# A two-layer transformer block whose activations come in by indexed gathers and leave by indexed scatters of GpSimd

**Profiler page.** One profiled execution on the slowest core, in us unless ns is written; L12 is line 12 of the kernel. 1 busy time (PEld: TensorE's weight loads), 2 busy tenths in 40 slices (PEclk: granted clock), 3 DMA queues, 4 the chain that ended last, 5 costly groups with the idle time before them and its releaser, 6 DMA issues.

```text
span 1100.5 us, 20839 instructions
## 1 busy us (share of the span) xinstructions
PE 1022.9 (93%) x5928; PEld 761.1 (69%) x5928; DVE 850.6 (77%) x1862; ACT 575.4 (52%) x967; POOL 613.4 (56%) x698
## 2 busy tenths in 40 slices
PE   4676589999999999799999999999999999999998
PEld 3454367777777776467777777777777777777775
DVE  5886668888888888777877778779679679678654
ACT  0442246666565665545555555564555555565444
POOL 5546446556556556465555555555565555555554
PEclk9987789999999999789999999999999999999999
DMA  5015011111111111000000000000000000000000
GB/s 159 15 46 186 1 29 30 27 27 27 29 29 29 26 27 28 1 1 1 1 11 0 0 10 0 10 0 0 11 0 0 11 0 0 11 0 0 10 1 10
DMA packets 23322, 22.21 MB, mean 20 GB/s; under 512 B 4832, under 2 KB 21344, under 8 KB 23008
## 3 DMA queue, kind: packets, MB, share of 16 engines
q1 hardware_dynamic: 23264, 21.62, 6.7%
HBM read 11.12 MB, written 2.10 MB: 12 GB/s over the span
## 4 chain that ended last, share of the span: by engine, by line
PE 83%; DVE 8%; issue 3%; POOL 3%; ACT 1%; DVEq 1%; DMA 1%; SPq 0%; POOLq 0%; ACTq 0%
PE PS L662 8%; PE PS L663 8%; PE PS L664 8%; PE PB L1045 6%; PE PB L1046 6%; PE PB L1048 6%; PE PT L1032 5%; PE PS L841 3%; PE PT L662 3%; PE PT L864 3%; PE PT L663 3%; PE PT L664 3%; PE PB L879 3%; PE PT L866 2%; PE PA L662 2%
## 5 line engine op out<-in xcount | busy, mean ns | idle before, releaser
L604 ACT ACTIVATE BUF<-PS 128x512 f32<-128x512 f32 x264 | 157.4, 596 | 203.7 <-PE PS L664 202.9
L1482 DVE TENSOR_TENSOR BUF<-BUF,PT 128x512 f32<-128x512 f32 x256 | 176.0, 687 | 15.9 <-DVE BUF L1476 3.4
L441 POOL TENSOR_TENSOR WL<-BUF,WH 128x512 fp32r<-128x512 f32 x88 | 115.5, 1312 | 106.8 <-ACT WH L611 106.8
L441 POOL TENSOR_TENSOR HID<-BUF,HID 128x512 fp32r<-128x512 f32 x88 | 113.8, 1293 | 92.0 <-ACT HID L611 91.7
L662 PE MATMUL PS<-YHI,GUH 128*128 (+1 forms) x400 | 159.5, 399 | 0.6 <-DVE X L1287 0.6
L663 PE MATMUL PS<-YLO,GUH 128*128 (+1 forms) x400 | 158.4, 396 | 0.0
L664 PE MATMUL PS<-YHI,GUL 128*128 (+1 forms) x400 | 157.2, 393 | 0.0
L441 POOL TENSOR_TENSOR PRX<-BUF,PRX 128x512 fp32r<-128x512 f32 x88 | 113.8, 1293 | 72.7 <-ACT PRX L611 72.5
L1476 DVE TENSOR_TENSOR BUF<-BUF,PS 128x512 f32<-128x512 f32 x128 | 87.8, 686 | 81.6 <-PE PS L664 48.0
L1262 DVE TENSOR_REDUCE MX<-PS 128x2 f32<-128x512 f32 (+1 forms) x192 | 128.4, 687 | 8.5 <-PE PS L830 5.2
L1476 DVE TENSOR_TENSOR BUF<-BUF,PT 128x512 f32<-128x512 f32 x128 | 87.3, 682 | 41.9 <-PE PT L664 41.8
(11 more groups left out here) (277 smaller groups left out, 2558.0 us busy)
## 6 DMA issues: line engine op xcount, KB each, us to landing
YLO<-YHI SPq DMA_DIRECT2D x256, 32.0 KB, 1.8
BUF<-gu SPq DMA_DIRECT2D x11, 384.0 KB, 3.2
WD<-wd SPq DMA_DIRECT2D x1, 2112.0 KB, 10.1
X<-x SPq DMA_DIRECT2D x4, 512.0 KB, 5.8
out<-X SPq DMA_DIRECT2D x8, 256.0 KB, 2.3
SEL<-cf SPq DMA_DIRECT2D x1, 1056.0 KB, 5.5
W<-small SPq DMA_DIRECT2D x1, 960.0 KB, 7.8
CF<-cf SPq DMA_DIRECT2D x1, 361.0 KB, 7.1
```

Of the source, the lines that this page charges most:

```text
L441: g.tensor_tensor(PRL[u % 3], PRF[u % 3], PRH[u % 3], ALU.subtract).then_inc(e_lo, 1)
L604: s.activation(SIL[u % 2], EG[u % 2], ACT.Silu).then_inc(e_silu, 1)
L1482: v.tensor_tensor(PRF[u % 3], SIL[u % 2], EC[u % 2] if u < PAIRS else EU[u % 2], ALU.mult).then_inc(e_prod, 1)
```

**Starting point.**

| | us |
|---|---|
| median of 2 runs | 1100.27 (1097.89 to 1102.64) |
| span of the profiled execution | 1100.5 |
| TensorE matmuls, busy | 1022.9 (93%) |
| DVE, busy | 850.6 (77%) |
| GpSimd (POOL), busy | 613.4 (56%) |
| ScalarE, busy | 575.4 (52%) |
| chain that ended last, TensorE's share | 83% |

**Reference program.**

```python
# layer 0, attention: one head, softmax over an axis of length 1, so the values are summed over the sequence
attention = jax.nn.softmax(attn_logits, axis=1)
values = jnp.einsum('bhqk,bhkd->bhqd', attention, v)
# layer 0, feed-forward: a recurrence over the 16 sequences, then a read-out
def step(c, xt):
    ft = jax.nn.sigmoid(xt @ wf.T + c @ uf.T + bf)
    it = jax.nn.sigmoid(xt @ wi.T + c @ ui.T + bi)
    gt = jnp.tanh(xt @ wc.T + c @ uc.T + bc)
    return ft * c + it * gt, None
h = jnp.tanh(jnp.einsum('tbi,oi->tbo', x, wo) + c_final @ uo.T + bo)
# layer 1, attention: 16 heads of 8, causal, with positions added to q and k
# layer 1, feed-forward: 64 routed experts (8 per row, from 4 of 8 groups) and a shared one
tidx, tw = _gate(x, gate_w, gate_bias)
```

**Patch.** Every load and store of X moves from SyncE to GpSimd and takes an index list. GpSimd fills ROW, a table of row numbers (row p of tile T is 128 T + p), with an iota, waits for it, and issues 32 gathers of 128 rows of 512 bytes, ahead of its memsets. The stores are issued by `store_chunk`: four scatters for a chunk, for chunk c - 1 after the low part of unit 11 in chunk c, and for the last chunk at the end, where GpSimd waits for all 32. GpSimd's loop over chunks is written out. The bytes moved and the places they go to are the same.

```diff
--- before.py
+++ after.py
@@ -102,6 +102,7 @@
         CWT = sb("CWT", [P, CHUNK], F16)
         IDR = sb("IDR", [P, P], F32R)
         ONES = sb("ONES", [P, P])
+        ROW = sb("ROW", [P, TILES], mybir.dt.uint32)
         EPST = sb("EPST", [P, TILES])
         EPS4 = sb("EPS4", [P, 4])
         MV = sb("MV", [P, TILES * 2])
@@ -162,6 +163,7 @@
         ld_gu = [sem(f"ld_gu{p}") for p in range(2)]
         gu_split = sem("gu_split")
         consts = sem("consts")
+        rows = sem("rows")
         ident_r = sem("ident_r")
         small_split = sem("small_split")
         qk_split = sem("qk_split")
@@ -265,9 +267,6 @@
 
         @block.sync
         def _(sp):
-            for q in range(4):
-                sp.dma_start(X[:, q * QUARTER * D:(q + 1) * QUARTER * D].rearrange("p (b h d) -> p b h d", h=2, d=D),
-                             x[4 * q:4 * q + 4].rearrange("b (h p) d -> p b h d", p=P)).then_inc(ld_x[q], 16)
             sp.dma_start(W[:, :], small.rearrange("p k m -> p (k m)")).then_inc(ld_w, 16)
             sp.dma_start(CF[:, :], cf32).then_inc(ld_cf, 16)
             sp.dma_start(VEC[:, :], vec).then_inc(ld_vec, 16)
@@ -299,17 +298,23 @@
                     spread_k(b, gr)
 
 
-            with sp.Fori(0, CHUNKS) as c:
-                sp.wait_ge(x4_done, c + 2)
-                sp.dma_start(out[bass.ds(c * 2, 2), :, :].rearrange("b (h p) d -> p b h d", p=P),
-                             X[:, bass.ds(c * CHUNK, CHUNK)].rearrange("p (b h d) -> p b h d", h=2, d=D)
-                             ).then_inc(stored, 16)
-            sp.wait_ge(stored, 16 * CHUNKS)
-
-
         @block.gpsimd
         def _(pool):
             g = nc.gpsimd
+            rows_in = x.rearrange("b s d -> (b s) d")
+            rows_out = out.rearrange("b s d -> (b s) d")
+            g.iota(ROW[:, :], [[P, TILES]], base=0, channel_multiplier=1).then_inc(rows, 1)
+            pool.wait_ge(rows, 1)
+            for T in range(TILES):
+                g.indirect_dma_start(X[:, T * D:(T + 1) * D], None, rows_in,
+                                     bass.IndirectOffsetOnAxis(ROW[:, T:T + 1], 0)).then_inc(ld_x[T // QUARTER], 16)
+
+            def store_chunk(c):
+                pool.wait_ge(x4_done, c + 2)
+                for T in range(4 * c, 4 * c + 4):
+                    g.indirect_dma_start(rows_out, bass.IndirectOffsetOnAxis(ROW[:, T:T + 1], 0),
+                                         X[:, T * D:(T + 1) * D], None).then_inc(stored, 16)
+
             g.memset(EPST[:, :], -0.5).then_inc(consts, 1)
             g.memset(ONES[:, :], 1.0).then_inc(consts, 1)
             g.memset(EPS4[:, :], EPS).then_inc(consts, 1)
@@ -446,15 +451,18 @@
                 g.tensor_tensor(WDL[:, cols], WD[:, cols], WDH[:, cols], ALU.subtract).then_inc(wd_lo, 1)
             for u in range(4):
                 low_hidden(0, u)
-            with pool.Fori(0, CHUNKS - 1) as c:
+            for c in range(CHUNKS):
                 for u in range(4, UNITS):
                     low_hidden(c, u)
-                    if u == PREP["rstd"]:
+                    if c < CHUNKS - 1 and u == PREP["rstd"]:
                         rstd_chunk(c + 1)
-                for u in range(4):
-                    low_hidden(c + 1, u)
-            for u in range(4, UNITS):
-                low_hidden(CHUNKS - 1, u)
+                    if c > 0 and u == PREP["turn"]:
+                        store_chunk(c - 1)
+                if c < CHUNKS - 1:
+                    for u in range(4):
+                        low_hidden(c + 1, u)
+            store_chunk(CHUNKS - 1)
+            pool.wait_ge(stored, 16 * TILES)
 
 
         @block.scalar
@@ -1104,7 +1112,7 @@
             dve.sem_inc(x4_done, 1)
             ch = Chain(dve, a_stats)
             for q in range(4):
-                dve.wait_ge(ld_x[q], 16)
+                dve.wait_ge(ld_x[q], 16 * QUARTER)
                 for T in range(q * QUARTER, (q + 1) * QUARTER):
                     ch.did(v.bn_stats(BN[:, T * 6:(T + 1) * 6], X[:, T * D:(T + 1) * D]))
                 ch.settle()
```

**Effect.** Change in run time: +4.3%.

The kernel with gathers and scatters took 1148.88 us (median of 2 runs, 1147.87 to 1149.88) against 1100.27 us. The ratio is 1.043, with a 95% interval of 1.0396 to 1.0464: slower. The profiled execution took 1149.88 us, with a span of 1148.1 us and a mean granted clock of 0.966.

A forecast was written before the change was run, and what follows sets the result against it. The opening waits for all of X through GpSimd's queue, TensorE bounds the expert stage, and the last store sets the end. 1100.3 + 35 (opening) + 2 (chunks) + 4 (end) = 1141 us, range 1127 to 1168.

The forecast's parts named there:

- Opening: Before the first scan step: 32 gathers precede GpSimd's constants and four rstd quarters, moving the release to 51.8 us, +35 us.
- The bracket for the price: Cost of one indirect issue on GpSimd, put between SyncE's load issue (0.93 us) and a GpSimd pass (1.3 us): 1.2 us.
- the price goes by the transfer and not by its rows: GpSimd's queue, all places: every indirect issue is charged the same estimated 1.2 us, with no term for rows.
- the order in GpSimd's queue gives nothing: Opening: gathers, constants (3.05 us) and rstd quarters (9.5 us) are simply added up on GpSimd, giving release at 51.8 us.
- Chunks: Expert stage, seven chunks: four scatters take 4.8 us against 4.3 us free, plus 1.3 us from other matmuls; +2 us altogether.
- End: Last store: GpSimd issues four scatters, 4.8 us, where SyncE issued one store in 0.38 us; +4 us.
- Sum: Whole kernel: 1100.3 + 35 + 2 + 4 = 1141 us; slower by over 2% given 0.91.
- The prediction's path to a time within 2%: GpSimd hands over an index list in 0.5 us; opening costs 12.5 us, end 1.7 us: 1114 us; within 2% given 0.08.

**Why the prediction was right, and where one of its steps was not.**

The main cause: GpSimd issues the 32 gathers one after the other, each 1.25 us of its queue (0.95 us and a gap of 0.30 us), ahead of the constants and inverse deviations on which the whole opening waits. With only the loads put back on SyncE the kernel took 1110.3 us, and with only the stores put back 1138.9 us, against 1102.1 us for the kernel before, run beside them. The change itself took 1148.9 us, beside 1100.3 us for the kernel before. The loads are some 37 us of the 48 us and the stores some 8 to 10 us.

- Opening, forecast +35 us from 32 gathers at an estimated 1.2 us, measured +37.15 us (the first step behind the inverse deviations at 54.05 instead of 16.90 us). The mechanism was right: an issue on GpSimd costs time, its transfer does not, and GpSimd's own work waits behind in the queue. The missing 2 us are 0.05 us for each gather and 0.9 us for the index table and the wait for it, which the sum had left out. The bracket for the price, between an issue of SyncE for 0.93 us and a pass of GpSimd for 1.3 us, held 1.25 us, but neither row had to do with it: a plain issue of GpSimd took 0.53 us, and the index list added 0.72 us. That 1.2 us came so near was luck. Without the lists the kernel took 1123.2 us.
- That the price goes by the transfer and not by its rows was assumed, not shown. It held: with 64 gathers of 64 rows the kernel took 1176.0 us against 1138.9 us with 32 of 128 rows (stores on SyncE in both).
- That the order in GpSimd's queue gives nothing was implied by adding up the queue. With GpSimd's memsets ahead of the gathers and its inverse deviations among them the kernel took 1140.0 us (1136.9 to 1142.5) against 1138.9 us (1137.5 to 1141.3), and the same step on DVE came at 55.73 instead of 54.19 us.
- Chunks, forecast +2 us, measured +1.3 us. The step here was that GpSimd's scatters are hidden up to the time between the end of its pass and TensorE's use of it, 3.3 us, and its idle time of 1.0 us, and up to 1.3 us more where turning and logits matmuls lengthen the units. It held: seven times four scatters lie on GpSimd, about 5.0 us each time against 4.3 us. In the last chunk, which has no such matmuls, the lag behind the kernel before grows by 0.7 us. In the six others the argument left nothing over, and 0.1 to 0.2 us were lost each time. The 1.3 us came from no row; in the trace of the kernel before, the two units with these matmuls near the scatters are 0.7 and 0.4 us longer than the others' 2.31 us. With plain transfers, where four take 2.26 us, the lag makes no step there at all. Of 35 us of GpSimd's new work there (28 scatters at 1.26 us) all but 1.3 us is hidden.
- End, forecast +4 us, measured +9.15 us. This is the step that failed: the term for the end was mis-sized. It counted the issues (the three further ones took 3.8 us) and left out what stands behind the last landing. GpSimd closes with a drain, and in these traces it takes 0.08 us for each transfer that GpSimd issued in the whole program: 5.30 us for 64, plain or indexed alike, 2.69 us for 32, and 0.07 us for none. In the kernel before the drain was over 5 us ahead of the end, since GpSimd finishes early and SyncE stores. With only the last chunk's store given back to SyncE the drain overlapped with the last matmuls, the end took 3.4 us instead of 12.7 us, and the kernel took 1140.6 us in its one execution.
- Sum, forecast 1141 us, measured 1148.9 us, inside the range of 1127 to 1168 us. Of the 7.9 us that are missing 5 us are the drain and 2 us the opening.

The prediction's path to a time within 2% was an index list handed over in 0.5 us. That was the time of a plain issue of GpSimd (0.53 us) and not of an indexed one. With that price the kernel without lists took 1.9% more than before (1.6 to 2.2%): 1123.2 us, where that path gave 1114 us, again with the drain left out.

The Trainium skill's page "DMA: Bandwidth & Descriptors", section "Issuing engines are not separate DMA queues", calls the time that a sequencer takes to initiate a transfer usually small relative to the transfer. Here it was not small: 1.25 us of GpSimd for 64 KB that land 2.4 us behind the issue, and 32 such issues in a row made 37 of 48 us.

Left open: what GpSimd does in the drain, and whether its time stays proportional above 64 transfers. What the gap of 0.30 us behind an indexed issue is, and whether a plain issue costs less with fewer rows, was not tried either.

**What to carry to other kernels.**

Price a move of transfers to GpSimd by the number of issues on its queue, not by bytes: here 1.25 us for an indexed one of 128 rows, 1.21 us for one of 64 rows, and 0.53 us for a plain one of 128 rows. Then ask what else of GpSimd's stands behind them. In this kernel's expert stage, which TensorE bounds, such a burst was free up to the slack of what GpSimd feeds it, which is read as the time between the end of its pass and its use, plus its idle time. Let SyncE issue the last transfer, whose own closing drain took 0.007 us here, so that GpSimd's drain can run beside the last work. With 60 transfers it ended 0.14 us ahead of SyncE and with 64 it ended 0.02 us behind, so more of them should bring it back onto the path; that is an estimate from these two traces. Look for the drain when a span ends well behind the last row of the timeline.

**What the runs showed of the hardware that was not expected.**

- The drain that ends GpSimd's program grows with the transfers that GpSimd issued, however long ago: 2.69 us for 32 scatters, 2.71 us (4.29 less 1.58 us of a pass beside it) for 32 gathers that ended 1090 us earlier, 5.00 us for 60 indexed ones, 5.30 us for 64 indexed and 5.30 us for 64 plain ones, and 5.33 us for 64 gathers of half the rows. The profile's views do not show it, only the distance to the end of the span does.
- An indexed transfer costs GpSimd 0.95 us and a gap of 0.30 us with 128 rows, 0.91 us and the same gap with 64 rows. A plain one of 128 rows costs 0.53 us without a gap.
